# Key mask of a two-layer cross-attention kernel: written into the score banks by ScalarE instead of added by TensorE

## The diff under test

The mask row, now copied to all 128 partitions of `neg`, is written by ScalarE over all 1,024 columns of the score banks ahead of each second-phase score group (`preset`), once DVE has read the group before. The two mask matmuls go, and all score matmuls add to what the bank holds. ScalarE writes group `c+1`'s mask straight behind `exps(c)`, and the next tile's first one at the end of its body. ScalarE's `queries(3)` stands ahead of `high_probs(0)` and `exps(2)`. In PE's order, queries 2 and 3 come ahead of scores 1 and 2, and score 3 comes behind `then(3)`. The last tile's own order gets presets too.

```diff
+            def load_neg(b):
+                sp.dma_start(neg[:], scratch["neg"].rearrange("p (b s) -> b p s", s=S)[b]).then_inc(neg_loaded, 16)
...
+            def preset(a, c, half):
+                if closes(a) and c == 1:
+                    act.wait_ge(y_made, 16 * NT)
+                else:
+                    act.wait_ge(shifted, 4 * a.n + c - (1 if closes(a) and c else 0))
+                act.wait_ge(neg_loaded, 16 * (half - 7))
+                act.activation(scores_of(a, c).rearrange("p b (h s) -> p (b h) s", s=S),
+                               neg[:].unsqueeze(1).to_broadcast([P, HEADS, S]), ACT.Copy).then_inc(neg_preset, 1)
+
+            def preset_next(second, a, c):
+                if not second or a is None:
+                    return
+                if c < 3:
+                    preset(a, c + 1, a.half)
+                else:
+                    preset(Tile(a.n + 1, a.half + a.u, 1 - a.u, False), 0, a.half + a.u)
...
                 exps(a, 0)
+                preset_next(second, a, 0)
                 queries(second, a, 2)
                 exps(a, 1)
+                preset_next(second, a, 1)
+                if second:
+                    queries(second, a, 3)
                 high_probs(a, 0)
                 exps(a, 2)
-                queries(second, a, 3)
+                preset_next(second, a, 2)
+                if not second:
+                    queries(second, a, 3)
                 high_probs(a, 1)
                 exps(a, 3)
...
                 x2_high(m, 3)
+                preset_next(second, a, 3)
...
-                wait(pe, shifted, n - 1 if closes(a) and c else n)
-                if closes(a) and c == 1:
-                    pe.wait_ge(y_made, 16 * NT)
+                if not second:
+                    wait(pe, shifted, n)
...
+                if second:
+                    pe.wait_ge(neg_preset, n - 4 * NT + 1)
                 for b in range(QB):
                     q = slice(b * P, (b + 1) * P)
-                    start = b % 2 == 0
-                    if second and start:
-
-                        pe.matmul(dst[:, b:b + 2].rearrange("p b (h s) -> p (b h) s", s=S), ones_r[:],
-                                  neg_r[:].unsqueeze(1).to_broadcast([P, 2 * HC, S]), start=True, stop=False,
-                                  skip_group_check=True)
-                        start = False
+                    start = b % 2 == 0 and not second
...
                 score(second, a, 0)
                 then(second, m, 0)
+                if second:
+                    queries(second, a, 2)
+                    score(second, a, 1)
+                    then(second, m, 1)
+                    turn(second, a, 0)
+                    queries(second, a, 3)
+                    score(second, a, 2)
+                    then(second, m, 2)
+                    turn(second, a, 1)
+                    then(second, m, 3)
+                    score(second, a, 3)
+                else:
...
```

More of the change, by code:

```diff
@@ L94, in build_layers @@
     x_sum = at("x_sum", [P, 2, N], F32, shared)
+    neg = at("neg", [P, S], F32, shared + 4 * KB)
     base = shared + 8 * KB
@@ L123, in build_layers @@
     kv_keep = at("kv_keep", [P, BS], F32, base + 28 * KB)
-    neg_row = at("neg_row", [1, BS], F32, base + 30 * KB)
+    neg_all = at("neg_all", [P, BS], F32, base + 30 * KB)
     kv_hi = at("kv_hi", [P, 2, DIM], F32R, base + 104 * KB)
@@ L133, in build_layers @@
     ident, tri = persist["ident"], persist["tri"]
-    ones_r, neg_r, ones = persist["ones_r"], persist["neg_r"], persist["ones"]
+    ones_r, ones = persist["ones_r"], persist["ones"]
     row_max, row_sum, row_inv = persist["row_max"], persist["row_sum"], persist["row_inv"]
@@ L186, in build_layers @@
         probs_ready, t_ready = sem("probs_ready"), sem("t_ready")
+        neg_preset, neg_loaded = sem("neg_preset"), sem("neg_loaded")
         pT_hi_made, pT_lo_made = sem("pT_hi_made"), sem("pT_lo_made")
@@ L229, in load_k @@
                                      src[h * HD:(h + 1) * HD, part]).then_inc(k_loaded, 16)
-                if layer:
-                    row = scratch["neg"].rearrange("a (b s) -> b a s", s=S)[b]
-                    sp.dma_start(neg_r[0:1, :].bitcast(F32), row).then_inc(k_loaded, 16)
+            def load_neg(b):
+                sp.dma_start(neg[:], scratch["neg"].rearrange("p (b s) -> b p s", s=S)[b]).then_inc(neg_loaded, 16)
             def load_v(layer, b):
@@ L297, in opening @@
                 sp.wait_ge(neg_made, 1)
-                sp.dma_start(scratch["neg"], neg_row[:]).then_inc(neg_stored, 16)
+                sp.dma_start(scratch["neg"], neg_all[:]).then_inc(neg_stored, 16)
                 for g in range(8, 10):
@@ L350, in body @@
                     if a is None:
+                        sp.wait_ge(x_lo_made, 4 * NT)
+                        load_neg(0)
                         sp.wait_ge(f_ready, 8 * NT)
@@ L375, in body @@
                     load_v(*following)
+                    load_neg(following[1])
             def load_h(n):
@@ L394, in _ @@
             pool.memset(half[:], 0.5)
-            pool.memset(neg_r[:].bitcast(F32), 0.0)
             pool.memset(k_hl[:].bitcast(F32), 0.0)
@@ L659, in body @@
                 if a is None and not second:
+                    preset(tile_of(NT), 0, NT // 2)
                     act.wait_ge(w1_loaded, 16 * 2 * JH)
@@ L801, in closing @@
                 queries(True, a, 0)
+                preset(a, 1, a.half)
                 queries(True, a, 1)
                 exps(a, 0)
+                preset(a, 2, a.half)
                 queries(True, a, 2)
                 exps(a, 1)
+                preset(a, 3, a.half)
                 queries(True, a, 3)
@@ L1097, in opening @@
                 mask_keys(8)
-                dve.tensor_scalar(neg_row[:], kv_keep[0:1, :], -NEG, NEG, ALU.mult, ALU.add).then_inc(neg_made, 1)
+                dve.tensor_scalar(neg_all[:], kv_keep[:], -NEG, NEG, ALU.mult, ALU.add).then_inc(neg_made, 1)
                 invert(False, a, 2)
@@ L1271, in score @@
                 if c == 0 and a.u == 0:
[L1272 to L1275, removed]
+                    pe.wait_ge(k_loaded, 128 * a.half + 128)
+                if second:
+                    pe.wait_ge(neg_preset, n - 4 * NT + 1)
                 for b in range(QB):
                     q = slice(b * P, (b + 1) * P)
-                    start = b % 2 == 0
-                    if second and start:
-                        pe.matmul(dst[:, b:b + 2].rearrange("p b (h s) -> p (b h) s", s=S), ones_r[:],
-                                  neg_r[:].unsqueeze(1).to_broadcast([P, 2 * HC, S]), start=True, stop=False,
-                                  skip_group_check=True)
-                        start = False
+                    start = b % 2 == 0 and not second
                     pe.matmul(dst[:, b], q_hi[:, c % 2, q], k_hl[:, 0, c], start=start, stop=False,
@@ L1503, in build @@
         persist = {"bias": sb("bias", [P, 6 * C + J]), "ident": sb("ident", [P, P]), "tri": sb("tri", [P, 2, S]),
-                   "ones_r": sb("ones_r", [P, P], F32R), "neg_r": sb("neg_r", [P, S], F32R), "ones": sb("ones", [P, 2]),
+                   "ones_r": sb("ones_r", [P, P], F32R), "ones": sb("ones", [P, 2]),
                    "row_max": sb("row_max", [P, 2, HEADS]), "row_sum": sb("row_sum", [P, 2, HEADS]),
@@ L1523, in build @@
             "v": nc.dram_tensor("v_scratch", [2, 2, BS, DIM], F32, kind="Internal").ap(),
-            "neg": nc.dram_tensor("neg_scratch", [1, BS], F32, kind="Internal").ap(),
+            "neg": nc.dram_tensor("neg_scratch", [P, BS], F32, kind="Internal").ap(),
             "x1_hi": nc.dram_tensor("x1_hi_scratch", [DIM, B * TOK], F32, kind="Internal").ap(),
```

## What the kernel has to compute

```python
q = (x @ Wq + bq); k = (ctx @ Wk + bk); v = (ctx @ Wv + bv)          # layer 0
x = x + softmax(q k^T / sqrt(32)) v @ Wo + bo
x = x + gelu(x @ W1 + b1) @ W2 + b2
Q, K, V = relu(x @ Wq.T + bq), relu(ctx @ Wk.T + bk), relu(ctx @ Wv.T + bv)   # layer 1
s = Q K^T / sqrt(32)
s = where(key_mask == 0, NEG, s); s = where(tril == 0, NEG, s)
x = layer_norm(softmax(s) * query_mask @ V + x) * gamma + beta
```

## The kernel as it stood

| what | value |
|---|---|
| time, median of 3 runs (range) | 2610.7 us (2610.04 to 2612.14) |
| the profiled execution: its time / span | 2610.9 us / 2609.1 us |
| PE busy, share of the span | 2536.2 us, 97% |
| DVE busy | 1361.6 us, 52% |
| ScalarE (ACT) busy | 1075.6 us, 41% |
| GpSimd (POOL) busy | 862.4 us, 33% |
| granted PE clock | 0.996 of full speed |
| chain that ended last | PE 83%, DVE 5%, issue 4%, ACT 3%, POOL 3%, DMA 1% |

### Profiler output for the unedited kernel

How to read it: one execution, slowest core, us unless ns; L and a number is a source line. 1 busy time by engine, 2 the same in 40 slices (tenths; PEclk the granted TensorE clock), 3 DMA queues, 4 the chain that set the end, 5 groups by cost and what they waited for, 6 DMA issues and landing times.

```text
span 2609.1 us, 33933 instructions
## 1 busy us (share of the span) xinstructions
PE 2536.2 (97%) x12488; PEld 2127.0 (82%) x12488; DVE 1361.6 (52%) x1931; ACT 1075.6 (41%) x1569; POOL 862.4 (33%) x594
## 2 busy tenths in 40 slices
PE   7899999999999999999999999999999999999996
PEld 6788888888888888888888888888888888888885
DVE  4555544555445554445532656555565655555556
ACT  4434333343333443333433344444444444444443
POOL 4421222212222122121212344544444454444445
PEclk9999999999999999999999999999999999999999
DMA  8412222022221122211252111211212111121200
GB/s 254 150 42 81 85 85 82 16 74 86 85 82 28 62 86 85 82 38 51 69 166 89 49 57 35 66 54 64 72 64 64 39 54 52 64 72 64 72 17 32
DMA packets 149690, 187.32 MB, mean 72 GB/s; under 512 B 56913, under 2 KB 65361, under 8 KB 149586
## 3 DMA queue, kind: packets, MB, share of 16 engines
q1 hardware_dynamic: 149586, 185.78, 22.2%
HBM read 110.25 MB, written 75.50 MB: 71 GB/s over the span
## 4 chain that ended last, share of the span: by engine, by line
PE 83%; DVE 5%; issue 4%; ACT 3%; POOL 3%; DMA 1%; SPq 0%; DVEq 0%; POOLq 0%; ACTq 0%
PE mlp L1198 27%; PE mlp L1220 20%; PE acc L1245 11%; PE acc L1336 7%; PE acc L1320 6%; PE turned L1303 3%; PE scores L1285 2%; DVE row_max L872 2%; PE scores L1289 2%; PE scores L1287 2%; DVE probs L874 2%; POOL q_lo L416 1%; PE scores L1281 1%; PE acc L1349 1%; POOL probs L407 1%
## 5 line engine op out<-in xcount | busy, mean ns | idle before, releaser
L835 DVE TENSOR_TENSOR g_lo<-g_full,g_hi 128x512 fp32r<-128x512 f32 x256 | 209.4, 818 | 564.2 <-ACT g_hi L621 564.1
L407 POOL TENSOR_TENSOR probs<-probs,row_inv 128x1024 f32<-128x1024 f32 x126 | 240.0, 1905 | 645.9 <-DVE row_inv L895 542.9
L615 ACT ACTIVATE g_full<-mlp,bias 128x512 f32<-128x512 f32 x256 | 176.2, 688 | 422.8 <-PE mlp L1198 422.7
L581 ACT ACTIVATE probs<-probs 128x1024 f32<-128x1024 f32 x126 | 133.4, 1058 | 327.6 <-DVE probs L874 327.6
L849 DVE TENSOR_TENSOR x_res<-mlp,x_res 128x512 f32<-128x512 f32 x192 | 132.2, 688 | 255.2 <-PE mlp L1220 254.6
L412 POOL TENSOR_TENSOR h_lo<-x_res,h_hi 128x512 fp32r<-128x512 f32 x64 | 82.4, 1288 | 421.6 <-ACT h_hi L607 421.6
L420 POOL TENSOR_TENSOR xo_lo<-x_res,xo_hi 128x512 fp32r<-128x512 f32 x64 | 82.7, 1291 | 389.0 <-ACT xo_hi L629 389.0
L1198 PE MATMUL mlp<-h_hi,w1b_hi 128*128 128x512 f32 x512 | 203.5, 398 | 0.0
L1245 PE MATMUL acc<-xo_hi,wq_hi 128*128 128x512 f32 x512 | 200.1, 391 | 2.9 <-POOL xo_lo L420 2.9
L1220 PE MATMUL mlp<-g_hi,w2b_hi 128*128 128x512 f32 x512 | 202.3, 395 | 0.3
L1198 PE MATMUL mlp<-h_hi,w1a_hi 128*128 128x512 f32 x512 | 201.9, 394 | 0.0
(11 more groups left out here) (165 smaller groups left out, 5909.1 us busy)
## 6 DMA issues: line engine op xcount, KB each, us to landing
x_in<-in_xT SPq DMA_DIRECT2D x16, 1024.0 KB, 7.1
x_res<-in_xT SPq DMA_DIRECT2D x16, 1024.0 KB, 12.7
x_hi_scratch<-h_hi SPq DMA_DIRECT2D x16, 1024.0 KB, 9.7
x_lo_scratch<-h_lo SPq DMA_DIRECT2D x16, 1024.0 KB, 11.6
y_scratch<-x_res SPq DMA_DIRECT2D x16, 1024.0 KB, 4.7
h_hi<-x_hi_scratch SPq DMA_DIRECT2D x16, 1024.0 KB, 5.8
h_lo<-x_lo_scratch SPq DMA_DIRECT2D x16, 1024.0 KB, 8.4
x_res<-y_scratch SPq DMA_DIRECT2D x16, 1024.0 KB, 5.5
```

What stands on the lines that cost most here:

```text
L407: pool.tensor_tensor(p3, p3, row_inv[:, c % 2].unsqueeze(2).to_broadcast([P, HEADS, S]), ALU.mult).then_inc(probs_ready, 1)
L581: act.activation(probs_of(a, c), probs_of(a, c), ACT.Exp, scale=SCALE).then_inc(exp_made, 1)
L615: act.activation(g_full[:, j % 2], mlp[:, j % 2], ACT.Gelu_apprx_tanh, bias=b1[:, JH * second + j:JH * second + j + 1]).then_inc(gelu_made, 1)
L835: dve.tensor_tensor(g_lo[:, j % 4], g_full[:, j % 2], g_hi[:, j % 4], ALU.subtract).then_inc(g_lo_made, 1)
```

## A guess before measuring

PE was taken to bound the second phase, by its own work and remaining waits. 2610.7 - 29 - 25 + 31 = 2588 us, lowered to 2584 for possible overlap and the last tile; range 2564 to 2597.

## Measured

Faster: a run takes 1.0% less time than it did.

The kernel after takes 2584.86 us (median of four runs, 2582.38 to 2587.69) against 2610.37 us for the kernel before: 25.5 us less, a ratio of 0.9898 with a 95% interval of 0.9887 to 0.991. The profiled execution took 2587.69 us, its span is 2585.9 us.

A forecast was written before the change was run, and what follows sets the result against it.

The forecast's parts named there:

- the waits might overlap: Second phase: new waits may overlap, one of two reasons for going from the sum of 2588 us to 2584.
- the last tile might gain: End of the second phase: the last tile should gain about 1 us, the other reason for going from 2588 to 2584.
- PE's own work and its waits make the time: Second phase: PE is busy nearly throughout, so its own work counts, plus whatever wait the new order leaves.
- 29 us of mask matmuls leave PE: Second-phase score groups: 128 mask matmuls removed, 0.23 us each from start to start, take 29 us from PE.
- the old waits cost about 25 us: Score groups of the kernel before: waits of 11.3 and 9.3 us, with recorded matmul tails perhaps 25 us, end.
- score 1 waits 1 us in first tiles and 0.2 in second ones: Ahead of score 1, 5.4 us behind score 0: a wait of about 1 us in first tiles, 0.2 in second.
- score 2 not at all: Ahead of score 2: the work placed ahead covers the score bank's turn-round, so no wait.
- score 3 waits 1.5 and 0.6 us: Ahead of score 3: queries 3 delay ACT's high probabilities, hence DVE's low passes and next reading out: 1.5 and 0.6 us.
- half a microsecond is lost in first tiles where an MLP sum comes late: First tiles of the second phase: PE waits half a microsecond where the sum of the MLP comes late.
- the new waits come to 31 us: Second phase in the new order: new waits average 2 us a tile, about 31 us, against 25 before.
- the kernel would be slower with each turn-round of the score banks: Score banks: every turn-round shows exp and preset in full, 48 times 2.2 us, giving 2662 us; chance of slower 0.05.

## Review

### Why the prediction was right

The cause of the 25.5 us, outright: PE bounds the second phase, and two things that gain more together than apart were done at once. The mask matmuls left PE, and the score groups moved away from the work they waited for. The new order alone, with the mask matmuls kept, gains 17.9 us. Leaving out the mask matmuls gains 9.4 us alone in the old order, where a chain through DVE, ACT and POOL stands between the score groups, and 18.0 us in the new one. Both together, with no key mask at all, gain 35.9 us; ScalarE's presets, which put the mask back, take some 10 of them. So of the 25.5 us the order makes 17.9, and the mask's move from TensorE to ScalarE adds some 8, a difference of two runs that is good to about 5 us by their intervals. How much of the 17.9 is PE's order and how much ScalarE's stays open.

The forecast was 2584 us, and 2584.86 us came out. That it hit within 1 us is luck. Its terms summed to 2588 us, and 4 us were taken off because the waits might overlap and the last tile might gain: the last tile gained 1.2 us, and no run shows the overlap. Step by step:

- That PE's own work and its waits make the time: right. PE is busy for 97% of the span in both profiles.
- That 29 us of mask matmuls leave PE: right as PE's work, since the score groups shrink from 7.8 to 5.9 us a tile, 31 us over the phase. It is not a gain that stands by itself, and the sum added it as one: leaving them out of the kernel before gave 9.4 us, as score 3 of first tiles starts 23.8 us behind the fourth hidden group of the MLP with or without them.
- That the old waits cost about 25 us: 28 by the distances between group starts.
- That score 1 waits 1 us in first tiles and 0.2 in second ones, and score 2 not at all: 0.97, 0.04 and 0.
- That score 3 waits 1.5 and 0.6 us because queries 3 hold back ACT's high probabilities: the mechanism was right, the size too large, 1.18 and 0.24 us. Putting the high probabilities ahead of queries 3 on ScalarE took this wait away and brought 2570.29 us.
- That half a microsecond is lost in first tiles where an MLP sum comes late: too small, 0.85 us at the sixth hidden group.
- That the new waits come to 31 us: 26. What was left out is about 6 us in groups that start a tenth of a microsecond more slowly behind a transpose or a wait. These two misses go opposite ways, and that is part of why the time came out so near.
- That the kernel would be slower with each turn-round of the score banks (from reading out a group to the start of the next) shown in full, at 2662 us: with the presets kept and the old order put back it took 2673.86 us. Slower is right, and the near figure is luck. The forecast counted 48 times 2.2 us, 106 us. The waits grew by about 62 us: 2.5 us at score 1 of each tile, but 1.3 at score 3, which waited for its queries and not for the bank, and 0.1 at score 2. Some 34 us more went where PE ran at half its clock behind waits of 2.5 to 3.6 us, which was in no term.

### What to carry to other kernels

Work taken from the busiest engine gains only where that engine, and not a chain through the others, sets when the next piece starts: measure from a common point to the start of the group that waits, before counting saved instructions. Moving work to an idle engine puts its latency in a chain, here exp and preset between two uses of a bank, and the order of the busy engine has to give other work to that stretch: the kernel with presets took 2673.86 us in the old order and 2584.86 in the new. On the idle engine the place in the queue matters as much as the load: swapping two neighbours on ScalarE gave some 15 us, and swapping preset and exp cost some 30.

### What the runs showed of the hardware

TensorE's clock falls in the midst of a busy phase. With the presets kept and the old order put back, PE stood idle for 3.56 us ahead of score 1, and its granted clock read 0.50 just after, the 1.2 GHz level of 2.4; it was 1.00 again in the window from 7 us after the restart, and the score matmuls stood 0.21 us apart in place of 0.12. In the kernel after, where the waits at the score groups are 0.9 us at most, the granted clock is 0.994 over the span.

The same wait did not always bring the clock down. With the presets kept and the old order put back the clock fell behind all 8 waits of 3.4 to 3.6 us at score 1 of first tiles, behind 6 of 7 of 2.6 us at score 1 of second tiles, behind 6 of 8 of 2.5 us at score 3 of first tiles, and behind none of 7 of 1.5 us at score 3 of second ones. With the mask matmuls left out of the kernel before it fell behind 2 of 8 waits of 2.1 us at score 3. One wait of 2.88 us, for the last query groups, passed at a granted clock of 1.00 in the kernel before and was followed by 0.51 in the kernel after.

A table load of ScalarE costs or not by what stands ahead of it. The load ahead of the exp takes 1.28 us in every kernel here. It lies hidden where ScalarE waits for DVE anyway; with the preset put ahead of the exp it came into the chain. The Trainium skill, "ScalarE: Activation LUTs", section "What ACT_TABLE_LOAD costs", states about 1283 ns for the load and about 1380 ns of drain with it; the trace agrees on the load, but the time from the end of the preset to the start of the exp was 1.31 us in all, so no drain of that size showed here.
